# Down products of the gathered expert blocks in three bf16 passes

### What does this kernel compute?

```python
h = silu(x @ gate[e].T) * (x @ up[e].T)          # layer 0, routed and shared experts
y = h @ down[e].T
out = sum_e combine[:, e] * y_routed[e] + sum_shared(y) / 2

h = gelu(x @ w1[e].T + b1[e])                    # layer 1, exact GELU
y = h @ w2[e].T + b2[e]
out = x + sum_e cw[:, e] * y[e]
```

### What was edited?

`halved` decides whose down product is made of three bf16 passes: it was the last dense set of the first stage alone. Now it is every set but the first in the first stage, and the sets from 4 up (nine blocks) in the second. GpSimd writes the low parts of those down weights too (1,152 columns). In the first stage VectorE multiplies into PSUM, ScalarE copies the high half out, VectorE subtracts to get the low half; this was done so in the last dense set. In the second stage the high half is the upper half of ScalarE's float32 word, and VectorE subtracts it and writes the low half in place. The subtraction now stands ahead of the selection matrices and the routing in VectorE's order. GpSimd prepares three sets ahead of the first stage instead of two, and its wait on the hidden values is one set looser.

```diff
     def halved(self, w):
-        return self.gated and self.dense(w) and w > 0
+        return w > 0 if self.gated else w >= 4
...
         def halves(n):
+            if not gated:
+                words = hid[:, n % NB, :, :].rearrange("p a n -> p (a n)").bitcast(BF16)
+                return words[:, 1::2], words[:, 0::2]
...
-                    after(po, h_ready, plan.starts(w - 2) if w >= 3 else 0)
+                    after(po, h_ready, plan.starts(w - 3) if w >= 4 else 0)
                     eb.low(po, w)
...
-                    if plan.halved(w) and s == 0:
-                        pe.wait_ge(eb.down_low, 1)
+                    if plan.halved(w):
+                        if s == 0:
+                            pe.wait_ge(eb.down_low, plan.halved_sets(w))
+                        if not gated:
+                            pe.wait_ge(lo_ready, plan.nth_halved(n) + 1)
...
-                            ins = pe.matmul(to, hid[:, r, part, t], weight(c), start=begin, stop=end)
+                            if not plan.halved(w):
+                                ins = pe.matmul(to, hid[:, r, part, t], weight(c), start=begin, stop=end)
+                                continue
+                            hi, lo = halves(n)
+                            t = slice((3 * part + i) * CAP, (3 * part + i + 1) * CAP)
+                            at = slice(eb.down_at + c * D, eb.down_at + (c + 1) * D)
+                            pe.matmul(to, hi[:, t], eb.high(w, at), start=begin, stop=False)
+                            pe.matmul(to, hi[:, t], eb.rest_of(w, at), start=False, stop=False)
+                            ins = pe.matmul(to, lo[:, t], eb.high(w, at), start=False, stop=end)
...
                         if plan.halved(w):
-                            act.wait_ge(hf_ready, s + 1)
+                            act.wait_ge(hf_ready, plan.nth_halved(n) + 1)
...
+                    if plan.halved(w) and gated:
+                        v.wait_ge(hi_ready, plan.nth_halved(n) + 1)
+                        hi, lo = halves(n)
+                        v.tensor_tensor(lo, k.PS[:, b, 0:wide], hi, ALU.subtract).then_inc(h_ready, 1)
+                    elif plan.halved(w):
+                        v.wait_ge(h_ready, n + 1)
+                        hi, lo = halves(n)
+                        v.tensor_tensor(lo, hid[:, n % NB, :, :].rearrange("p a n -> p (a n)"), hi, ALU.subtract).then_inc(lo_ready, 1)
                     if w > 0 and s == 0:
                         hots(w + 1)
                     routing(w, s)
-                    if plan.halved(w):
-                        v.wait_ge(hi_ready, s + 1)
-                        hi, lo = halves(n)
-                        v.tensor_tensor(lo, k.PS[:, b, 0:wide], hi, ALU.subtract).then_inc(h_ready, 1)
...
-LOW_AHEAD = 2
+LOW_AHEAD = 3
```

More of the change, by code:

```diff
@@ L895, in halved, with nth_halved, halved_sets @@
     def halved(self, w):
-        return self.gated and self.dense(w) and w > 0
+        return w > 0 if self.gated else w >= 4
+    def nth_halved(self, n):
+        w, _ = self.steps[n]
+        return sum(1 for x, _ in self.steps[0:n] if self.halved(x)) if self.halved(w) else None
+    def halved_sets(self, w):
+        return sum(1 for x in range(w + 1) if self.halved(x))
     def ready_block(self, n):
@@ L1335, in experts @@
         hi_ready = k.sem(ctx, tag + "hi_ready")
+        lo_ready = k.sem(ctx, tag + "lo_ready")
         down_mm = k.sem(ctx, tag + "down_mm")
```

### What does the profiler show before the change?

The page is one execution under the profiler, slowest core; times in us unless marked ns, Lnnn a source line. Parts: engine busy times, 40 slices in busy tenths (PEclk is TensorE's granted clock), DMA queues, the critical chain, the costliest instruction groups (busy, mean ns, idle before and its releaser), DMA issues. The chain is left out here.

```text
span 419.3 us, 9294 instructions; the slowest of 8 cores (413.8 to 419.3 us)
## 1 busy us (share of the span) xinstructions
PE 381.0 (91%) x3535; PEld 302.2 (72%) x3535; DVE 268.6 (64%) x626; ACT 231.6 (55%) x583; POOL 164.5 (39%) x133
## 2 busy tenths in 40 slices
PE   0748999899999999999999999999899998999995
PEld 0635688568998889867665656569867967889994
DVE  3578875663764653146779999959568476954413
ACT  1565565526555456233689686755255554866740
POOL 4000450236588787243129121330014414576451
PEclk9986999899999999999999999999999999999998
DMA  7930999995888883011403000000079920287011
GB/s 172 234 96 3 311 318 330 331 331 204 302 268 297 323 281 117 19 31 40 149 0 78 1 2 0 2 0 2 0 176 318 344 96 0 70 268 273 27 40 54
DMA packets 14863, 61.89 MB, mean 148 GB/s; under 512 B 4059, under 2 KB 8348, under 8 KB 10596
## 3 DMA queue, kind: packets, MB, share of 16 engines
q1 hardware_dynamic: 11764, 45.23, 34.1%
q0 software_dynamic: 2784, 15.92, 11.3%
q10 hardware_dynamic: 272, 0.16, 0.1%
HBM read 58.95 MB, written 2.29 MB: 146 GB/s over the span
## 5 line engine op out<-in xcount | busy, mean ns | idle before, releaser
L973 POOL TENSOR_TENSOR ex_f<-ex_f 128x768 bf16<-128x768 f32 (+3 forms) x57 | 95.9, 1707 | 52.2 <-DMA ex_f<-ex_w_dram 20.8
L1528 PE MATMUL PS<-ex_f,ex_hid 128*124 128x192 f32 x300 | 57.7, 336 | 0.0
L1528 PEld LDWEIGHTS PS<-ex_f,ex_hid 128*124 128x124 f32 x300 | 47.7, 186 | 3.6 <-issue 1.0
L1755 DVE TENSOR_TENSOR ex_hid<-ex_sg,PS 128x372 f32<-128x372 f32 x32 | 17.3, 540 | 43.4 <-ACT ex_sg L1624 43.2
L1624 ACT ACTIVATE ex_sg<-PS 128x372 f32<-128x372 f32 x38 | 18.3, 481 | 39.2 <-PE PS L1476 39.2
L1464 PE MATMUL PS<-ex_xg,ex_f 128*128 128x124 bf16 x228 | 39.6, 217 | 0.0
L1465 PE MATMUL PS<-ex_xg,ex_f 128*128 128x124 bf16 x228 | 39.6, 219 | 0.0
L1466 PE MATMUL PS<-ex_xg,ex_f 128*128 128x124 bf16 x228 | 39.4, 215 | 0.0
L62 PE MATMUL PS<-ident 128*128 128x256 bf16 x203 | 27.4, 281 | 3.7 <-PEq L541 1.7
L552 POOL MEMSET at_qT<- 64x372 f32 x2 | 0.8, 403 | 67.3 <-issue 67.3
L1607 ACT ACTIVATE ex_xg<-PS 64x124 bf16<-64x124 f32 x100 | 26.6, 266 | 0.9
(11 more groups left out here) (391 smaller groups left out, 973.5 us busy)
## 6 DMA issues: line engine op xcount, KB each, us to landing
ex_f<-ex_w_dram SPq DMA_DIRECT2D x10, 1728.0 KB, 14.5
ex_f<-ex_w_dram SPq DMA_DIRECT2D x8, 1155.0 KB, 22.1
mm_wr<-mm_wr_dram SPq DMA_DIRECT2D x1, 2304.0 KB, 39.7
mm_wr<-emb_dram SPq DMA_DIRECT2D x6, 352.0 KB, 13.2
mm_wi<-mm_wi_dram SPq DMA_DIRECT2D x2, 1024.0 KB, 43.8
ex_returned<-ex_y SPq DMA_DIRECT2D x21, 93.0 KB
mm_wo<-mm_wo_dram SPq DMA_DIRECT2D x1, 1728.0 KB, 43.8
mm_wg<-mm_wg_dram SPq DMA_DIRECT2D x2, 768.0 KB, 32.1
```

The costliest lines, as they stand in the source:

```text
L973: return e.tensor_tensor(self.rest_of(w, cols), self.f[:, w % self.slots, cols], self.high(w, cols), ALU.subtract)
L1528: ins = pe.matmul(to, hid[:, r, part, t], weight(c), start=begin, stop=end)
L1755: v.tensor_tensor(hid[:, n % NB, 0, 0:wide], sg[:, n % 2, 0:wide], k.PS[:, b, 0:wide], ALU.mult).then_inc(h_ready, 1)
```

### How fast was the old version?

| What | Value |
| --- | --- |
| time, median of 3 runs | 423.97 us (422.75 to 425.25) |
| profiled execution | 421.71 us, its slowest core's span 419.3 us |
| busy share of the span | PE 91%, DVE 64%, ACT 55%, POOL 39% |
| gathered blocks, first stage | down products from 104.1 to 179.4 us |
| gathered blocks, second stage | down products from 363.7 to 411.8 us |
| PE busy, 130 to 160 us and 370 to 395 us | 29.05 of 30 us; 25.00 of 25 us |
| POOL busy, the same stretches | 23.69 of 30 us; 17.22 of 25 us |
| nine bf16 down passes, 128x192 (last dense set) | start 182.81 us, next matmul 183.63 us |
| granted TensorE clock in those stretches | 1.00 of full speed |

### What was predicted before the run?

The prediction took TensorE to set the pace in both expert stages, busy over 90% of the time. From 424 us it took 2 us off for the first stage and added 9 for the second: 431 us, range 424 to 437.

### Faster or slower?

Run time went up by 12.8%.

The changed kernel takes 479.02 us (475.67 to 487.70, four runs) against 423.36 us (422.63 to 425.25): the ratio is 1.128, with a 95% interval of 1.120 to 1.137. By the ratio it is 54 us slower. The profiled execution took 487.70 us and was the slowest of the four; its core 1, which the page shows, spans 485.9 us, while core 6 spans 469.7 us. Lengths of stages are therefore given for core 6 too, and as medians of the eight cores.

A forecast was written before the change was run, and what follows sets the result against it.

The forecast's parts named there:

- the sum: Whole kernel: 424 us, less 2 us in the first stage, plus 9 us in the second, gives 431 us.
- TensorE gains 0.31 us on six products: Down products, both stages: bf16 passes at 0.27 us a product replace fp32 at 0.33 us, about 7 us in all.
- The subtraction takes 0.9 us, the matrices 0.90 us: Second stage, VectorE: subtracting 744 columns takes about 0.9 us, writing the selection matrices 0.90 us, before the gather starts.
- The first stage gains 2 us, as GpSimd had idle time: First stage: GpSimd's 6.25 us a set exceeds TensorE's 5.5 us, but its idle time absorbs this; -2 us.
- The second stage loses 9 us, as the matrices now stand behind GELU and subtraction: Second stage: gathers wait for later matrices, +10 us, less 1 us at the last two blocks.
- The link itself: Second stage: matrices wait for GELUs and subtraction, the gather for matrices; a cycle becomes about 5.9 us against 4.5 us.
- the 10 of the sum: Second stage: seven gathers delayed by 1.4 us each, +10 us before the 1 us taken off.
- seven waits of 1.4 us: Second stage: the gathers after sets 4 to 10 each start later, 7 x 1.4 = +10 us.

### Why was the prediction wrong?

The forecast was 431 us, slower by 7; the kernel took 479 us. The direction was right, but the loss it was forecast from is not the one that makes most of the time: that mechanism was missing from the sum. The main cause: GpSimd's low parts of the down weights lengthen its unbroken runs (from 4.18 to 6.24 us a set in the first stage, from 2.25 to 4.3 us in the second, and up to 12.85 us where sets follow without a pause), and VectorE's instructions with two inputs in SBUF wait for the end of a run. With only those low parts added to the kernel before (and GpSimd's earlier start and looser wait), the ratio to the kernel before was 1.103, 44 us more (466.55 against 421.56 us). With only those low parts left out of the change it fell from 1.128 to 1.056 (445.39 us), and with one operand of the first stage's matrices moved to PSUM, all else kept, to 1.096 (461.85 us). Each point below opens with what the forecast said.

- **TensorE gains 0.31 us on six products.** Right in size: eighteen passes from 430.17 to the last one's start at 431.75, plus a pitch of 0.09, are 1.67 us, against the 1.95 us of fp32. None of it reached the end: TensorE was idle more than it saved.
- **The subtraction takes 0.9 us, the matrices 0.90 us.** This is the step that failed, the price of VectorE's instructions while GpSimd runs. Free, they take 0.98 and 0.53 us. But in the change they took up to 10.43 and 7.89 us. I had taken the length of an instruction from one row as what it costs, and did not ask whether GpSimd was running. The trace of the kernel before had the answer: its matrices ranged from 0.54 to 3.33 us in one form. VectorE's timeline and GpSimd's, kernel before:

```profile
123.53 3.33 DVE L1192 TENSOR_TENSOR ex_rt_hot<-routes,ex_rt_qs 124x372 bf16<-124x372 f32 x1
```

```profile
122.27 4.18 POOL L973 TENSOR_TENSOR ex_f<-ex_f 128x1536 bf16<-128x1536 f32 x2
```

- That one ends at 126.86, 0.41 us after GpSimd's run (126.45). It cost little then (TensorE waited 1.8 us for matrices in that stage, as it had work in hand); with 6.24 us runs it waited 16.3 us.
- **The first stage gains 2 us, as GpSimd had idle time.** It lost 21 us on core 6 (107.5 to 128.6), and 25 by the medians of the cores. I priced GpSimd's added work as its own time only, and so it seemed to fit. With the matrices reading PSUM the stage took 112.8 us instead of 132.4 (medians of the cores).
- **The second stage loses 9 us, as the matrices now stand behind GELU and subtraction.** It lost 30 us on core 6 (55.6 to 85.7). The link itself was sized about right: with GpSimd's added parts left out, the stage took 68.4 us, and 58.9 us when the matrices were then put ahead again, 9.5 us for the order against the 10 of the sum. Some of that agreement is luck: the sum had seven waits of 1.4 us, and of the seven measured (11.6 us) four were 1.07 to 1.26 us, one 0.65, one 1.94, and one of 4.27 us stood behind a subtraction that GpSimd held. At the change's own load of GpSimd the same move gave nothing (478.15 us), since the held subtraction then kept the additions behind it waiting.
- **TensorE's clock.** The sum had none. The mean granted clock fell from 0.981 to 0.915 on core 6 (0.912 to 0.939 over the cores of the other three executions), and the nine matmuls of a gather took 1.09 instead of 0.66 us behind a long wait. As I read it, this follows from the waits and makes them dearer; what it costs was not measured by itself. The Trainium skill, "TensorE: Matmul & The Clock Gate", section "What's actually happening", has the two levels of 2.4 and 1.2 GHz set by how busy TensorE has been; that the clock is lower behind the waits agrees with it.
- **What stays open.** Without the added low parts and with the second stage's old order, the kernel is still 15 us slower than before (436.59 against 421.75 us), and its first stage took 118.4 us against 107.5 us (113.0 by the median of the cores). Held instructions are a part of it still: the matrices took up to 5.07 us beside a run of four (8.29 us), and TensorE waited 8.7 us for them. But VectorE and ScalarE have one more link in each step there too, VectorE's order is the new one, and GpSimd's wait is looser. Which of these makes how much of the 5 to 11 us was not taken apart.

### What carries over to other kernels?

Before giving GpSimd more work, list VectorE's instructions with two SBUF inputs that run beside it and add to each the time that is left of GpSimd's run, not the share of GpSimd's idle time. A spread between the shortest and the longest execution of one form (0.54 to 3.33 us here) can be such a wait, though the profile counts it as busy; take the shortest as the cost and look at GpSimd's timeline for the rest. Where such an instruction feeds TensorE, one operand in PSUM took it out of the conflict here (13 of 13 matrices at 0.53 to 0.55 us). Shorter GpSimd runs did less: with GpSimd's wait on the hidden values put back to where it was, one set tighter, the kernel gained 6 us (ratio 1.115), and runs of less than a set were not tried.

### What did the runs show of the hardware?

- The wait of a VectorE instruction with two SBUF inputs for GpSimd can last over a run of GpSimd's instructions, not one: 17.72 us beside twelve instructions of 17.12 us. A pause of 0.16 us between the run and an indirect DMA's issue (164.43 to 164.59) was enough for the VectorE instruction to go (160.72 to 164.84).
- The wait can begin ahead of the run's recorded start, where the issue of an indirect DMA stands right before the run. This routing instruction, 0.19 us when free, began inside the issue, 0.66 us ahead of the run, and ended 0.05 us after it. With GpSimd's wait on the hidden values one set tighter, the next run came 1.5 us behind the issue, and the same instruction took 0.19 us inside that issue. Changed kernel, VectorE and GpSimd:

```profile
125.89 6.94 DVE L1256 SCALAR_TENSOR_TENSOR ex_rt_off<-ex_rt_off,ex_rt_inside 124x30 f32<-124x30 f32 x1
```

```profile
125.38 1.14 POOL L962 DMA_INDIRECT ex_f<-ex_w_dram,ex_rt_owner_i  x1 [6.97 <-PE PS L1552]
126.55 6.23 POOL L982 TENSOR_TENSOR ex_f<-ex_f 128x1536 bf16<-128x1536 f32 x3
```

- It isn't so in every case. Where VectorE's subtraction had begun just before GpSimd's run (448.15 and 448.19), the matrices behind it took 1.79 us and came between GpSimd's instructions, whose run of three stretched from 4.31 to 5.74 us. The same came three more times in the other kernels, each time with the subtraction 0.04 or 0.05 us ahead. Who is first seems to matter; this was seen and not tested.
- The runs grow: up to six instructions in the first stage and nine in the second in the changed kernel, and twelve in three of the others (17.12 to 24.81 us). As I read it, this is because VectorE's stop stops TensorE but not GpSimd; it was not tested by itself.
